# A Mamba layer with a mixture of experts on one core: the program's head and tail are reordered, and the last experts' matrices are loaded at once

### What is the reference?

```python
x = x + mamba(layernorm(x))          # in_proj 256 -> 2*512, causal conv of 4 taps, silu,
                                     # two selective scans (16 states, 512 channels), y1 - y2, out_proj
x = x + ffn(layernorm(x))

# ffn: 8 experts of 256 -> 512 -> 256, top 2 of 8 by the gate; every expert is computed for every token
t = x * rsqrt(mean(x * x) + 1e-6) * norm_weight
combine = softmax over the top 2 gate logits, zero for the others
def body(acc, params):
    W1, B1, W2, B2, c = params
    h = gelu(tokens @ W1.T + B1)
    o = h @ W2.T + B2
    return acc + c[:, None] * o, None
ffn = x + out
```

### Which lines change?

Tail. The names `w1_tail` and `w2_tail` are views of `rep` and `ring`, which nothing needs once the scans are over. One wait covers all of their users, and then SyncE issues the loads of both matrices of expert 7 and of all eight experts of the last pass, nine pairs with a semaphore each. The first matmuls of expert e + 2 are placed between the second matmuls of e and of e + 1, and ScalarE's GELU of an expert runs before it drains the next one. In the tail no table of Exp and Ln is put back after each GELU. For expert 7 of the chunk before, the hidden layer goes to `zs` in place of `g`.

Head. LayerNorm's statistics on VectorE come ahead of most memsets, and GpSimd's part ahead of the constants' wait; TensorE, ScalarE and VectorE wait for three loads (`front_in`) ahead of the first matmuls, and for the other weights later. The 16 copies of dd for group 0 are issued ahead of the spreads of the B and C rows and of chunk 1's load, eight by SyncE and eight by ScalarE, as soon as the bank of dt (0, 0) is free.

```diff
 def end_uses():
     return ([("out", s) for s in range(2)]
-            + [n for un in range(FFN_AT) for n in ffn_uses(un)]
-            + [("t", k) for k in range(KD)] + [("lg",), ("ct",)] + [("b2", s) for s in range(2)]
-            + [("last", *n) for e in range(-1, E) for s, k in ((0, e + 1), (1, e + 1), (2, e), (3, e)) if 0 <= k < E
-               for n in ffn_uses((FFN_AT + UE * k + s) % UNITS)])
+            + [("w1", e, hb) for e in (E - 2, E - 1) for hb in range(HB)] + [("w2", E - 2, s) for s in range(2)]
+            + [("t", k) for k in range(KD)] + [("lg",)] + [("w2", E - 1, s) for s in range(2)]
+            + [("last", "w1", e, hb) for e in range(2) for hb in range(HB)] + [("ct",)] + [("b2", s) for s in range(2)]
+            + [n for e in range(E) for n in
+               [("last", "w2", e, s) for s in range(2)]
+               + ([("last", "w1", e + 2, hb) for hb in range(HB)] if e + 2 < E else [])])
...
+        w1_tail = rep[:].rearrange("p a b c d -> p (a b c d)").rearrange("p (e k h) -> p e k h", e=E, k=KD)
+        w2_tail = ring[:].rearrange("p a b -> p (a b)")[:, 0:(E + 2) * HB * DM].rearrange("p (e h) -> p e h", e=E + 2)
...
+        def spread_first(eng, jj):
+            for n in range(N4):
+                eng.dma_start(rep[D32 * n:D32 * (n + 1), 0, jj, :, :],
+                              dd[D32 * jj:D32 * (jj + 1), 0, :, :]).then_inc(rep_in[0], 16)
...
         # TensorE
+            def tail_first_pe(e):
+                pe.wait_ge(w_tail_in[e], 32)
+                for hb in range(HB):
+                    first_pe(("last", "w1", e, hb), w1_tail[:, e], post)
+            def tail_second_pe(e):
+                pe.wait_ge(g_done, E * NCH + e + CARRIED + 1)
+                for s in range(2):
+                    second_pe(("last", "w2", e, s), w2_tail[:, e], g2[e % 2], post)
...
+            pe.wait_ge(consts, 1)
+            hn_pe(0, pre)
+            pe.wait_ge(front_in, 16 * N_FRONT)
+            x_pe(range(NB), pre)
             pe.wait_ge(weights_in, 16 * N_WEIGHTS)
             pe.wait_ge(consts, 3)
-            hn_pe(0, pre)
-            x_pe(range(NB), pre)
...
             out_pe(NCH, range(2), post)
-            for un in range(FFN_AT):
-                ffn_pe(NCH - 1, un, post)
+            turn = E * NCH + CARRIED - 1
+            pe.wait_ge(w1_in, 16 * turn)
+            for hb in range(HB):
+                first_pe(("w1", E - 2, hb), w1b, post)
+            pe.wait_ge(w_tail_in[E], 32)
+            for hb in range(HB):
+                first_pe(("w1", E - 1, hb), w2_tail[:, E].rearrange("p (k h) -> p k h", k=KD), post)
+            pe.wait_ge(w2_in, 16 * turn)
+            pe.wait_ge(g_done, turn)
+            for s in range(2):
+                second_pe(("w2", E - 2, s), w2b, g, post)
             t_pe(NCH, post)
             logits_pe(post)
+            pe.wait_ge(g_done, turn + 1)
+            for s in range(2):
+                second_pe(("w2", E - 1, s), w2_tail[:, E + 1], zs, post)
+            for e in range(2):
+                tail_first_pe(e)
             ct_pe(NCH, post)
             b2_pe(post)
-            for e in range(-1, E):
-                if e + 1 < E:
-                    for s in range(2):
-                        ffn_pe(NCH, (FFN_AT + UE * (e + 1) + s) % UNITS, post, g2[(e + 1) % 2], ("last",))
-                if e >= 0:
-                    for s in range(2, UE):
-                        ffn_pe(NCH, (FFN_AT + UE * e + s) % UNITS, post, g2[e % 2], ("last",))
+            for e in range(E):
+                tail_second_pe(e)
+                if e + 2 < E:
+                    tail_first_pe(e + 2)
...
         # ScalarE
+            def tail_first_act(e):
+                if e == 0:
+                    post.wait_full(act, ("w2", E - 2, 1))
+                elif e == 1:
+                    post.wait_full(act, ("w2", E - 1, 1))
+                else:
+                    post.wait_full(act, ("last", "w2", e - 2, 1))
+                for hb in range(HB):
+                    first_act(("last", "w1", e, hb), g2[e % 2], post)
...
             for br in range(BR):
                 delta_act(0, 0, br, pre)
+            pre.wait_freed(act, ("dt", 0, 0))
+            for jj in range(2, N4):
+                spread_first(act, jj)
...
-            for un in range(UE):
-                ffn_act(un, post)
-            ybar_act(NCH)
-            for un in range(UE, FFN_AT):
-                ffn_act(un, post)
+            for e, buf in ((E - 2, g), (E - 1, zs)):
+                if e == E - 1:
+                    ybar_act(NCH)
+                    post.wait_full(act, ("out", 1))
+                for hb in range(HB):
+                    first_act(("w1", e, hb), buf, post)
+                gelu_act(e, buf, post)
             t_act(post)
+            tail_first_act(0)
+            act.preload_act_table_set(EXP_LN)
             gate_act(NCH)
+            gelu_act(0, g, post, ("last",))
             acc_act(NCH)
+            tail_first_act(1)
             ct_act(NCH, post)
-            for e in range(E):
-                for s in range(2):
-                    ffn_act((FFN_AT + UE * e + s) % UNITS, post, g2[e % 2], ("last",))
+            gelu_act(1, zs, post, ("last",))
+            for e in range(2, E):
+                tail_first_act(e)
+                gelu_act(e, g2[e % 2], post, ("last",))
...
         # VectorE
+            chain.link(dve.memset(held[:, :], 0.0))
+            dve.sem_inc(scan_done, SCAN0)
+            dve.memset(taps[:], 0.0).then_inc(hc_done, 1)
+            ln_dve(0, chain)
             dve.memset(u[:], 0.0)
...
             dve.wait_ge(consts, 3)
-            ln_dve(0, chain)
+            dve.wait_ge(front_in, 16 * N_FRONT)
             for b in range(NB):
                 conv_dve(0, 0, b, pre, chain)
...
         # GpSimd
+            front_pool(0, chain)
             pool.wait_ge(consts, 3)
-            front_pool(0, chain)
...
         # SyncE
             store_bc(0, pre)
-            load_chunk(xln, 1, x_in)
+            pre.wait_freed(sync, ("dt", 0, 0))
+            for jj in range(2):
+                spread_first(sync, jj)
             spread_rows(0, 0, 0, b_in[0])
             spread_rows(0, 0, 1, c_in[0])
             spread_rows(0, 1, 0, b_in[1])
-            spread_group(0, 0, pre)
+            load_chunk(xln, 1, x_in)
...
-            for e in range(E - CARRIED, E):
-                post.wait_full(sync, ("w1", e, HB - 1))
-                load_w1(e + 1)
-                post.wait_full(sync, ("w2", e, 1))
-                load_w2(e + 1)
+            wait_all(sync, (nsum_done, NSUM0 + UNITS * NCH), (carried, KEPT0 + 1 + UNITS * NCH),
...
+            sync.dma_start(w2_tail[:, E], w1_d[E - 1].rearrange("p k h -> p (k h)")).then_inc(w_tail_in[E], 16)
+            sync.dma_start(w2_tail[:, E + 1], w2_d[E - 1]).then_inc(w_tail_in[E], 16)
+            for e in range(E):
+                sync.dma_start(w1_tail[:, e], w1_d[e]).then_inc(w_tail_in[e], 16)
+                sync.dma_start(w2_tail[:, e], w2_d[e]).then_inc(w_tail_in[e], 16)
             for s in range(2):
                 post.wait_freed(sync, ("w2", E - 1, s))
             sync.dma_start(out_d[NCH - 1].rearrange("(t p) d -> p t d", p=P), acc[:, :, :]).then_inc(stored, 16)
-            for e in range(E - 1):
-                post.wait_full(sync, ("last", "w1", e, HB - 1))
-                load_w1(e + 1)
-                post.wait_full(sync, ("last", "w2", e, 1))
-                load_w2(e + 1)
```

More of the change, by code:

```diff
@@ L45 @@
 RMS_EPS = 1e-6
-N_WEIGHTS = 18
+N_FRONT, N_WEIGHTS = 3, 15
 DVE_STEPS = 24
@@ L234, in mamba_moe_kernel @@
         ybank = ctx.enter_context(nc.psum_tensor("ybank", [P, T], F32))
+        front_in = sem("front_in")
         weights_in = sem("weights_in")
@@ L273, in mamba_moe_kernel @@
         g_done = sem("g_done")
+        w_tail_in = [sem(f"w_tail_in{i}") for i in range(E + 1)]
         acc_add = sem("acc_add")
@@ L454, in bt_pe, with first_pe, second_pe, ffn_pe @@
                                   stop=True), ("bt", un))
-            def ffn_pe(f, un, ph, g=g, at=()):
+            def first_pe(name, w1b, ph):
+                hb = name[-1]
+                ph.wait_free(pe, name)
+                for k in range(KD):
+                    ins = pe.matmul(ph.tile(name)[:, :], w1b[:, k, tok(hb)], tT[:, k, :], start=(k == 0),
+                                    stop=(k == KD - 1))
+                ph.full(ins, name)
+            def second_pe(name, w2b, g, ph):
+                ph.wait_free(pe, name)
+                for i in range(2):
+                    for hb in range(HB):
+                        ins = pe.matmul(ph.tile(name)[:, i * DM:(i + 1) * DM], g[:, hb, tok(2 * name[-1] + i)],
+                                        w2b[:, hb * DM:(hb + 1) * DM], start=(hb == 0), stop=(hb == HB - 1))
+                ph.full(ins, name)
+            def ffn_pe(f, un, ph):
                 e, s = ffn_stage(un)
@@ L459, in ffn_pe @@
                 for name in ffn_uses(un):
```

(66 more changed lines are left out.)

### What does the profiler show before the change?

One profiled execution on the slowest core, in us unless ns is written; L12 is line 12 of the kernel. 1 busy time (PEld: TensorE's weight loads), 2 busy tenths in 40 slices (PEclk: granted clock), 3 DMA queues, 4 the chain that ended last, 5 costly groups with the idle time before them and its releaser, 6 DMA issues.

```text
span 4486.7 us, 54534 instructions
## 1 busy us (share of the span) xinstructions
PE 3794.1 (85%) x13386; PEld 1904.3 (42%) x13386; DVE 3718.7 (83%) x4111; ACT 3105.1 (69%) x4810; POOL 3626.6 (81%) x1676
## 2 busy tenths in 40 slices
PE   4888888888888888889888888888878888888877
PEld 2444344444444344444444434444434444444444
DVE  5798888989898898989889898988989898898800
ACT  4777767677777767777676777777677676767633
POOL 3888888988889888988889888888889888897700
PEclk8999998999899998998899889998889898998988
DMA  5354444535444454544545354453535345363411
GB/s 128 100 135 108 119 118 117 142 103 135 104 124 120 121 134 111 135 107 109 125 117 146 99 133 109 114 133 103 147 104 143 96 119 129 102 150 99 119 47 47
DMA packets 210634, 521.90 MB, mean 116 GB/s; under 512 B 45914, under 2 KB 73186, under 8 KB 210116
## 3 DMA queue, kind: packets, MB, share of 16 engines
q1 hardware_dynamic: 210244, 517.63, 45.5%
HBM read 235.26 MB, written 11.67 MB: 55 GB/s over the span
## 4 chain that ended last, share of the span: by engine, by line
PE 45%; DVE 22%; issue 17%; ACT 11%; DMA 1%; SPq 1%; DVEq 1%; POOL 1%; ACTq 0%; POOLq 0%
PE bank L477 14%; PE bank L468 14%; DVE ring L847 12%; PE ybank L443 5%; PE bank L489 3%; PE bank L415 2%; DVE ring L830 2%; PE bank L407 2%; DVE bank L809 2%; ACT g L696 2%; ACT dA L681 2%; DVE acc L875 2%; PE bank L453 1%; PE bank L424 1%; ACT g L691 1%
## 5 line engine op out<-in xcount | busy, mean ns | idle before, releaser
L847 DVE TENSOR_TENSOR_SCAN ring<-dA,h,ring 128x512 f32<-128x512 f32 x2048 | 2484.6, 1264 | 460.8 <-ACT dA L681 436.1
L1055 POOL TENSOR_TENSOR ring<-ring,BC 128x1024 f32<-128x1024 f32 x1024 | 2217.2, 2182 | 514.8 <-DVE ring L847 514.3
L681 ACT ACTIVATE dA<-rep,Asc 128x512 f32<-128x512 f32 x2051 | 1364.5, 686 | 641.7 <-DVE ring L847 586.3
L1043 POOL TENSOR_TENSOR ring<-rep,BC 128x2048 f32<-128x2048 f32 x289 | 1309.7, 4532 | 73.2 <-DMA rep<-dd 55.8
L477 PE MATMUL bank<-w2b,g 128*128 128x256 f32 x4288 | 1142.8, 427 | 165.8 <-ACT g L696 140.8
L468 PE MATMUL bank<-tT,w1b 128*128 128x512 f32 x2208 | 1126.6, 653 | 159.7 <-DVE u L812 57.7
L477 PEld LDWEIGHTS bank<-w2b,g 128*128 128x128 f32 x4288 | 907.8, 217 | 498.9 <-issue 347.7
L468 PEld LDWEIGHTS bank<-tT,w1b 128*128 128x128 f32 x2208 | 425.8, 205 | 839.1 <-issue 652.9
L443 PE MATMUL ybank<-ring,sel 128*32 128x512 f32 x4096 | 609.9, 642 | 98.8 <-DVE zs L856 59.3
L691 ACT ACTIVATE g<-bank,b 128x512 f32<-128x512 f32 x536 | 356.4, 683 | 404.7 <-PE bank L468 403.2
L830 DVE TENSOR_TENSOR ring<-rep,bank 128x2048 f32<-128x2048 f32 x225 | 508.7, 2261 | 21.5 <-DMA rep<-dd 21.5
(11 more groups left out here) (117 smaller groups left out, 2301.1 us busy)
## 6 DMA issues: line engine op xcount, KB each, us to landing
rep<-dd SPq DMA_DIRECT2D x2064, 128.0 KB, 2.3
w1b<-in_w SPq DMA_DIRECT2D x138, 512.0 KB, 4.1
w2b<-in_w SPq DMA_DIRECT2D x138, 512.0 KB, 3.5
BC<-bc_rows SPq DMA_DIRECT2D x268, 256.0 KB, 7.4
xln<-in_x SPq DMA_DIRECT2D x18, 512.0 KB, 6.0
out<-acc SPq DMA_DIRECT2D x18, 512.0 KB, 5.6
x<-in_x SPq DMA_DIRECT2D x17, 512.0 KB, 6.8
bc_rows<-dbl SPq DMA_DIRECT2D x17, 128.0 KB, 2.3
```

The lines of the kernel that those rows point to most:

```text
L681: act.activation(dA[DA_BANK[i]][:, :], rep[:, un // UG % 2, jj, 0, :], ACT.Exp, scale=Asc[:, a:a + 1]).then_inc(dA_done, 1)
L847: dve.tensor_tensor_scan(s, dA[DA_BANK[i]][:, :], s, h[:, k, i:i + 1], ALU.mult, ALU.add).then_inc(scan_done, 1)
L1043: pool.tensor_tensor(states(pu, 0, N4), rep[:, un // UG % 2, :, 1, :], row, ALU.mult).then_inc(b_pool, 1)
L1055: pool.tensor_tensor(products(pu, 2 * half, 2), states(pu, 2 * half, 2), row, ALU.mult).then_inc(hc_done, 1)
```

### What were the times without the change?

| | |
|---|---|
| time, median of 3 runs | 4488.6 us (4473.14 to 4488.85) |
| profiled execution, its own time | 4488.56 us |
| its span | 4486.7 us |
| granted TensorE clock, mean | 0.903 |
| PE busy | 3794.1 us, 85% |
| VectorE busy | 3718.7 us, 83% |
| GpSimd busy | 3626.6 us, 81% |
| ScalarE busy | 3105.1 us, 69% |

### Faster or slower?

Change in run time: -1.8%.

The changed kernel takes 4403.8 us (median of 4 runs, 4403.2 to 4404.5) where the kernel before, on the same chips, took 4485.0 us (4473.1 to 4488.9). The ratio is 0.9823, 95% interval 0.9803 to 0.9843: 81 us or 1.8% less. In the profiled execution (4403.42 us) the span is 4401.6 us and the mean granted clock 0.905.

What follows compares the result with a forecast made beforehand. The prediction left the loop unchanged and summed its two ends: one chain of waits bounds the head, TensorE with holes the tail. 4488.6 - 14 (head) - 64 (tail) = 4410 us, range 4388 to 4438.

Steps and rivals of the forecast that it cites:

- 6.9 + 6.9 us for an expert: Tail, last pass: first and second matmuls of one expert, with matrices loaded ahead and GELUs behind matmuls, instead of 20.4 us.
- 64 us were forecast: Tail: the program was to end near 4423 us instead of 4486.7, 64 us saved.
- the prediction's 172.5 us: Tail, output projection's start to program end: TensorE's work 155 us, stalls 8, clock below full speed 6, end 3.5.
- The work: Tail, TensorE: 9.9 us for the projection, about 138 for ten experts, 7 for transposes, logits and bias; 155 us.
- the clock term: Tail, TensorE: 6 us added because the granted clock would stay below full speed.
- 8 us of stalls: Tail, TensorE: pauses around the top-2 chain, the store and the bank handovers, about 8 us together.
- The end: Tail: the last term added to reach the program's end, 3.5 us.
- The rival of the prediction: Tail: unbroken matmuls get the clock's lower level, 145 us become 290, time about 4550 us; slower was given 0.02.
- 14 us were forecast: Head, before the loop: the summed saving of its reordered work and copies, about 14 us.
- LayerNorm first: Head, VectorE: statistics put ahead of memsets and constants, with x landed at 7 or 8 us, gives about 6 us.
- The copies: Head: copies of dd issued first, on two engines, make rep complete some 10 us earlier relative to its input.
- 2 or 3 us were to be given back: Head: GpSimd's first product waits for B rows queued behind rep, taking back 2 or 3 us.

### Why was the prediction right in the whole, and where its steps were off?

The forecast was 4410 us with a range of 4388 to 4438; the kernel took 4403.8, 1.8% less than before. The main cause is the tail: with the tail alone changed the kernel took 4418.2 us against 4487.5, 69 us less. With the head alone changed it took 4474.3 us, 13 less. What the tail lost before was TensorE's pauses and the lower clock behind them: for the same 548 matmul records PE was idle for 50.7 us and busy for 181.4 before, idle for 3.7 and busy for 155.1 after.

- **What bounds the tail.** The prediction took TensorE's matmuls, with holes for the next matrix, as the bound behind the loop, and 6.9 + 6.9 us for an expert once the holes are gone. That holds: 20.4 us became 13.8.
- **The size of the tail.** 64 us were forecast, 73.3 are in the traces: the prediction's 172.5 us from the projection's start to the end came out as 163.2. The work, put at 155 us, was nearly right: 155.1 us of busy PE, of which 1.7 belong to the clock term, so 153.4. What was mis-sized is what was added to it: 8 us of stalls against 3.7 us of idle PE, and 6 us for a granted clock below full speed against 1.7 (8.61 us instead of 6.91 for one expert's second matmuls). The end took 4.4 us, put at 3.5. No row stood behind the stalls or the clock term. The stretches in which PE never paused were granted 1.00, so a dense row of matmuls had next to nothing to pay for the clock. The rival of the prediction, an unbroken row at the lower level and 4550 us, is refuted by the same stretches. The lower clock came behind the holes: 0.57 in the 3.5 us just behind a hole of 4.6 us, with 8.80 us for first matmuls that otherwise take 6.87, and in the kernel whose last-pass holes were closed by the order of two waits alone, 1.00 and 6.87 us. The Trainium skill, "TensorE: Matmul & The Clock Gate", section "HAM oscillation — how this bites in real kernels", describes this pattern, a wait for a DMA after which the next matmuls start at the lower clock; by that section the trace agrees.
- **What the change's space bought.** The prediction credited the early loads of all matrices and the reordered GELUs together with the tail, without dividing. The runs divide it in part. In the last pass the loss was due to the order of two waits on SyncE, not to the single pair of buffers: with that order alone changed, in the old buffers, the kernel took 4439.8 us against 4487.5, and 41.3 of the 45.7 us that the change gains in that stretch came with it. The all-at-once loads are worth 4.4 us more there, the last hole. The remaining 27.6 us of the tail's 73.3 lie before it, from the projection to the last pass's first second matmuls (88.3 us before, 60.7 after), where a GELU had stood between an expert's first and second matmuls (4.1 us of drain, table load and GELU, twice, with the slower clock behind it), where the top-2 chain had stood between the logits and the bias, and where one load had been late (3.2 us ahead of the first matmuls of the last pass's second expert, which then took 10.01 us). So the early loads have a part here too. How the 27.6 us divide between them, the reordered GELUs and the top-2 chain is read from the two chains; it was not tried by itself.
- **The head.** 14 us were forecast and 11.8 (trace) or 13 (run with the head alone changed) came, but by errors that cancel, which is luck. LayerNorm first was put at 6 us; its statistics started 10.1 us earlier, as x landed at 4.4 us and not at 7 or 8, and the first dt bank was free 8.9 us earlier (42.5 instead of 51.5). The copies were to bring `rep` some 10 us earlier relative to that bank; it was 10.9. Together `rep` was complete 19.8 us earlier. The step that failed is what follows: 2 or 3 us were to be given back because GpSimd waits for the B rows behind `rep`. GpSimd did start 3.6 us behind `rep`, but this held nobody. What held VectorE, for 8.8 us, was chunk 1's x, whose load the change had moved behind twelve spreads, and the prediction has no term for it. Of the 19.8 us at `rep` 10.9 were left at the second unit's scans, and 11.8 at the projection. With the load moved forward again the wait was gone and the second unit started 9.2 us earlier in one pair of profiles, 7.2 in another; side by side the medians were 4392.9 and 4400.9 us, with overlapping runs, so what the wait costs in the end is open.

On the eight copies that were given to ScalarE: issuing took SyncE 0.63 us each, 10 us for sixteen, and with two engines eight each 5.4 and 5.6 us. What of the 10.9 us is due to the second engine and what to the place ahead of the spreads was not tried apart. The Trainium skill, "DMA: Bandwidth & Descriptors", section "Issuing engines are not separate DMA queues", says that issuing from several engines saves only the time of initiating. The trace agrees: with both engines issuing, the DMA engines moved 218 GB/s between 42 and 55 us, and with SyncE alone 228 GB/s between 48 and 64 us in the kernel before.

### What carries over to other kernels?

When a single buffer seems to be the reason for a wait, look first at what the issuing engine is waiting for: one that waits in order for the later reader before it issues the load for a buffer already free makes the hole itself, and the order of two waits alone gave nine tenths of what the change gained in that stretch (41.3 of 45.7 us). Price a hole ahead of matmuls with the slow start behind it (here 4.6 + 1.9 us), and don't charge a dense row of matmuls for a clock that was lower behind pauses (6 us were charged here, 1.7 came). And when loads change places in a queue, follow every load that moved back to its first reader, in that engine's own order: a gain of 19.8 us at VectorE's first product was 10.9 us at the second unit's scans because of one.

### What did the runs show of the hardware that was not expected?

- TensorE, busy without a pause for over 60 us (30.00 of 30 us in two stretches running), was granted a clock of 1.00; the changed kernel's loop, with pauses and PE busy at about 86%, was granted 0.90 or 0.91 in each of its stretches of 525 us.
- The same program's time varies from run to run by more than some of these kernels differ: the kernel before took 4467.4 to 4492.2 us in nine runs on one chip. Its four runs beside the changed kernel ranged over 16 us, where the changed kernel's ranged over 1.3; no run here shows why.
- Loading nine pairs of matrices, 9.4 MB, took SyncE about 12.8 us to issue (4236.96 to 4249.74 us) and moved at 335 to 425 GB/s between about 4239 and 4260 us, in slices of 1.6 us, while the matmuls of the projection ran beside it at 9.95 us, as they did without loads (9.93 us before).
